# Every group's FFN in two halves of 256 tokens, the first one period earlier

### What is the reference?

```python
# one decoder layer: flow attention (16 heads of 16, causal sums), then
h = layernorm(x + attn @ Wo + bo)
ffn = gelu(h @ W1 + b1) @ W2 + b2           # 256 -> 1024 -> 256
x1 = layernorm(x + layernorm(h + ffn))
# then a routed layer with 8 experts, one for each token (largest logit)
logits = x1 @ router_w.T
h = square(relu(x1 @ expert_fc[e]))         # 256 -> 1024
out = layernorm(x1 + h @ expert_proj[e].T)  # 1024 -> 256
```

### What does the change do?

Every group's FFN is done in two halves. The `h` steps (tokens 0 to 255 of a group, chunks 0 and 1, sums in `po0`) now run for all groups, in the period of the group's own `p` stage, behind the norms of its first two chunks. The `b` steps (chunks 2 and 3, sums in `po1`) run one period later. The addition of the FFN to its input, `b_add`, is split into `b_half` and `b_add`. All matmuls of the first FFN product are thus over 256 columns. The lists of all engines are in a new order; those of TensorE for the repeated periods and for the end are shown, the other lists are left out.

```diff
 PE_ORDER = [
-    ("p_share2", 0), ("b_turn", 0), ("d_count", 0), ("a_proj", 0), ("a_proj", 1), ("b_turn", 1), ("a_proj", 2),
-    ("b_up", 0), ("a_proj", 3), ("a_proj", 4), ("a_proj", 5), ("b_down", 0), ("b_up", 1), ("p_pairs", 0), ("p_kt", 0),
-    ("b_down", 1), ("b_up", 2), ("p_mix", 0), ("a_dots1", 0), ("c_route", 0), ("p_out", 0), ("c_logit", 0),
-    ("b_up", 3), ("p_kt", 1), ("p_pairs", 1), ("b_down", 2), ("p_mix", 1), ("p_out", 1), ("a_share1", 0), ("b_up", 4),
-    ("b_down", 3), ("c_route", 1), ("p_pairs", 2), ("c_logit", 1), ("b_up", 5), ("b_down", 4), ("b_down", 5),
-    ("p_kt", 2), ("b_up", 6), ("p_mix", 2), ("a_dots2", 0), ("p_out", 2), ("c_route", 2), ("p_pairs", 3),
-    ("c_logit", 2), ("p_kt", 3), ("b_up", 7), ("p_mix", 3), ("a_comp", 0), ("p_out", 3), ("b_down", 6),
-    ("c_route", 3), ("c_logit", 3), ("b_down", 7),
+    ("p_share2", 0), ("b_turn", 0), ("d_count", 0), ("a_proj", 0), ("b_turn", 1), ("a_proj", 1), ("a_proj", 2),
+    ("b_up", 0), ("a_proj", 3), ("a_proj", 4), ("a_proj", 5), ("b_up", 1), ("b_down", 0), ("p_kt", 0), ("b_up", 2),
+    ("p_pairs", 0), ("b_down", 1), ("b_down", 2), ("b_up", 3), ("p_mix", 0), ("a_dots1", 0), ("b_down", 3),
+    ("c_route", 0), ("p_out", 0), ("b_up", 4), ("c_logit", 0), ("p_kt", 1), ("p_pairs", 1), ("b_down", 4),
+    ("b_up", 5), ("p_mix", 1), ("p_out", 1), ("b_up", 6), ("a_share1", 0), ("b_down", 5), ("b_up", 7), ("c_route", 1),
+    ("b_down", 6), ("h_turn", 0), ("c_logit", 1), ("p_kt", 2), ("h_turn", 1), ("b_down", 7), ("h_up", 0),
+    ("p_pairs", 2), ("h_up", 1), ("h_down", 0), ("h_up", 2), ("h_down", 1), ("h_up", 3), ("h_down", 2), ("h_down", 3),
+    ("p_mix", 2), ("a_dots2", 0), ("p_out", 2), ("h_up", 4), ("c_route", 2), ("p_pairs", 3), ("c_logit", 2),
+    ("p_kt", 3), ("h_up", 5), ("p_mix", 3), ("a_comp", 0), ("h_down", 4), ("p_out", 3), ("h_up", 6), ("h_down", 5),
+    ("c_route", 3), ("h_up", 7), ("c_logit", 3), ("h_down", 6), ("h_down", 7),
 ]
 
 PE_LAST = [
-    ("b_turn", 7, 0), ("b_turn", 7, 1), ("b_up", 7, 0), ("d_count", 5, 0), ("b_up", 7, 1), ("b_down", 7, 0),
-    ("b_up", 7, 2), ("b_down", 7, 1), ("b_up", 7, 3), ("b_down", 7, 2), ("b_up", 7, 4), ("b_down", 7, 3),
-    ("b_up", 7, 5), ("c_route", 6, 0), ("b_down", 7, 4), ("b_up", 7, 6), ("b_down", 7, 5), ("c_logit", 6, 0),
-    ("b_up", 7, 7), ("b_down", 7, 6), ("c_route", 6, 1), ("b_down", 7, 7), ("m_turn", 0, 0), ("c_logit", 6, 1),
-    ("c_route", 6, 2), ("m_up", 0, 0), ("m_turn", 1, 0), ("c_logit", 6, 2), ("c_route", 6, 3), ("c_logit", 6, 3),
-    ("m_up", 1, 0), ("m_turn", 2, 0), ("d_count", 6, 0), ("m_down", 0, 0), ("c_route", 7, 0), ("m_up", 2, 0),
-    ("m_turn", 3, 0), ("m_down", 1, 0), ("c_logit", 7, 0), ("c_route", 7, 1), ("m_up", 3, 0), ("m_down", 2, 0),
-    ("c_logit", 7, 1), ("c_route", 7, 2), ("c_logit", 7, 2), ("c_route", 7, 3), ("m_turn", 4, 0), ("c_logit", 7, 3),
-    ("d_count", 7, 0), ("m_up", 4, 0), ("m_turn", 5, 0), ("m_down", 3, 0), ("m_up", 5, 0), ("m_down", 4, 0),
+    ("d_count", 5, 0), ("b_turn", 7, 0), ("b_turn", 7, 1), ("b_up", 7, 0), ("b_down", 7, 0), ("b_up", 7, 1),
+    ("b_up", 7, 2), ("b_down", 7, 1), ("b_up", 7, 3), ("c_route", 6, 0), ("b_down", 7, 2), ("c_logit", 6, 0),
+    ("b_up", 7, 4), ("b_down", 7, 3), ("c_route", 6, 1), ("b_down", 7, 4), ("b_up", 7, 5), ("c_logit", 6, 1),
+    ("b_up", 7, 6), ("b_down", 7, 5), ("b_up", 7, 7), ("b_down", 7, 6), ("b_down", 7, 7), ("m_turn", 0, 0),
+    ("c_route", 6, 2), ("m_up", 0, 0), ("c_logit", 6, 2), ("m_turn", 1, 0), ("c_route", 6, 3), ("c_logit", 6, 3),
+    ("m_up", 1, 0), ("d_count", 6, 0), ("m_turn", 2, 0), ("c_route", 7, 0), ("c_logit", 7, 0), ("c_route", 7, 1),
+    ("c_logit", 7, 1), ("c_route", 7, 2), ("c_logit", 7, 2), ("c_route", 7, 3), ("c_logit", 7, 3), ("m_down", 0, 0),
+    ("m_up", 2, 0), ("m_turn", 3, 0), ("m_down", 1, 0), ("m_up", 3, 0), ("d_count", 7, 0), ("m_turn", 4, 0),
+    ("m_down", 2, 0), ("m_up", 4, 0), ("m_down", 3, 0), ("m_turn", 5, 0), ("m_up", 5, 0), ("m_down", 4, 0),
 ]
 
...
-LAG = {"a": 0, "p": 1, "b": 2, "c": 3, "d": 4}
+LAG = {"a": 0, "p": 1, "h": 1, "b": 2, "c": 3, "d": 4}
 
 
 def all_groups(first, order, last, steps):
@@ -337,13 +342,7 @@
         def q_of(g):
             return r2[:].rearrange("p (m c) d -> p m (c d)", m=KT) if g == 1 else qT[:]
 
-        def ffn_chunks(g):
-            return range(NC // 2, NC) if g == 0 else range(NC)
-
-        def ffn_columns(g):
-            return slice(T // 2, T) if g == 0 else slice(0, T)
-
-        HALF = slice(0, T // 2)
+        HALF, REST = slice(0, T // 2), slice(T // 2, T)
 
         xs_d = nc.dram_tensor("routed_rows", [(E * NT + 1) * P, ROW], F32, kind="Internal").ap()
 
@@ -681,7 +680,9 @@
             def half_turn(g, half, m):
                 ev["n1"].wait(pe, g, NC // 2)
                 if m == 0:
-                    pe.wait_ge(w1_scaled, KT + 1)
+                    if g == 0:
+                        pe.wait_ge(w1_scaled, KT + 1)
+                    ev["gelu"].wait(pe, g - 1, FT)
                 else:
                     ev["half_tc"].wait(pe, g, 1)
                 for c in range(NC // 2):
@@ -700,9 +701,11 @@
 
             def half_down(g, half, f):
                 ev["half_gelu"].wait(pe, g, f + 1)
-                if f == 0:
-                    ev["sig"].wait(pe, g + 1, 4)
+                if f == 0 and g == 0:
+                    ev["sig"].wait(pe, 1, 4)
                     pe.wait_ge(tables_in, 16 * 9)
+                elif f == 0:
+                    ev["r2"].wait(pe, g - 1, NC // 2)
                 for c in range(NC // 2):
                     last = nc.tensor.matmul(po0[:, c * D:c * D + D], hT[:, f % 2, chunk(c)], w2[:, f, :],
                                             start=(f == 0 and c == 0), stop=(f == FT - 1), skip_group_check=True)
@@ -711,12 +714,10 @@
             def turn(g, half, m):
                 ev["n1"].wait(pe, g, NC)
                 if m == 0:
-                    ev["gelu"].wait(pe, g - 1, FT)
-                    if g == 0:
-                        ev["half_gelu"].wait(pe, g, FT)
+                    ev["half_gelu"].wait(pe, g, FT)
                 else:
                     ev["n1tc"].wait(pe, g, 1)
-                for c in ffn_chunks(g):
+                for c in range(NC // 2, NC):
                     last = nc.tensor.transpose(pb[:, chunk(c)], n1[:, half, c, chunk(m)], ident[:])
                 last.then_inc(S["n1t"], 1)
 
@@ -726,7 +727,7 @@
                 else:
                     ev["gelu"].wait(pe, g, f)
                 for k in range(KT):
-                    last = nc.tensor.matmul(pb[:, ffn_columns(g)], w1[:, k, chunk(f)], n1T[:, k, ffn_columns(g)],
+                    last = nc.tensor.matmul(pb[:, REST], w1[:, k, chunk(f)], n1T[:, k, REST],
                                             start=(k == 0), stop=(k == KT - 1), skip_group_check=True)
                 last.then_inc(S["w1"], 1)
 
@@ -734,8 +735,9 @@
                 ev["gelu"].wait(pe, g, f + 1)
                 if f == 0:
                     ev["r2"].wait(pe, g - 1, NC)
-                    ev["v"].wait(pe, 1, 4)
-                for c in ffn_chunks(g):
+                    if g == 0:
+                        ev["v"].wait(pe, 1, 4)
+                for c in range(NC // 2, NC):
                     last = nc.tensor.matmul((po0, po1)[c // 2][:, (c % 2) * D:(c % 2) * D + D],
                                             hT[:, f % 2, chunk(c)], w2[:, f, :],
                                             start=(f == 0 and c % 2 == 0), stop=(f == FT - 1),
@@ -934,13 +936,13 @@
 
             def take_h(g, half, m):
                 ev["n1t"].wait(act, g, m + 1)
-                nc.scalar.activation(n1T[:, m, ffn_columns(g)], pb[:, ffn_columns(g)], ACT.Copy)\
+                nc.scalar.activation(n1T[:, m, REST], pb[:, REST], ACT.Copy)\
                     .then_inc(S["n1tc"], 1)
 
             def gelu(g, half, f):
                 ev["w1"].wait(act, g, f + 1)
                 ev["w2"].wait(act, g, f - 1)
-                nc.scalar.activation(hT[:, f % 2, ffn_columns(g)], pb[:, ffn_columns(g)], ACT.Gelu, bias=b1[:, f:f + 1])\
+                nc.scalar.activation(hT[:, f % 2, REST], pb[:, REST], ACT.Gelu, bias=b1[:, f:f + 1])\
                     .then_inc(S["gelu"], 1)
 
             def take_row(g, half, c):
@@ -1345,14 +1347,23 @@
                 ev["r1"].wait(dve, g, c + 1)
                 stats(g, 0, r1[:, c], c)
 
-            def add_h(g, half, _):
+            def add_h(g, chunks, bank_of):
+                for c in chunks:
+                    ev["h1b"].wait(dve, g, c + 1)
+                    ev["g2"].wait(dve, g - 1, c + 1)
+                    nc.vector.tensor_tensor(r2[:, c], bank_of[:, (c % 2) * D:(c % 2) * D + D], h1b[:, half_of(g), c],
+                                            ALU.add).then_inc(S["r2"], 1)
+
+            def half_of(g):
+                return g % 2
+
+            def add_half(g, half, _):
+                ev["half_w2"].wait(dve, g, FT)
```

(58 more changed lines are left out.)

14 lines of the change are left out of this document (6 added, 8 removed), and 13 rows, old and new, of tables (DVE_LAST, POOL_LAST).

### Where does the old version spend its time?

How to read it: one execution, slowest core, us unless ns; L and a number is a source line. 1 busy time by engine, 2 the same in 40 slices (tenths; PEclk the granted TensorE clock), 3 DMA queues, 4 the chain that set the end, 5 groups by cost and what they waited for, 6 DMA issues and landing times.

```text
span 901.9 us, 18877 instructions
## 1 busy us (share of the span) xinstructions
PE 837.7 (93%) x6726; PEld 642.7 (71%) x6727; DVE 587.1 (65%) x1334; ACT 259.0 (29%) x473; POOL 334.0 (37%) x425
## 2 busy tenths in 40 slices
PE   7678998999999999999999798999999999999994
PEld 3366666566666666666666566688899999999994
DVE  7879677878878978978978836255434444444332
ACT  2224413424424424424424213232221122221110
POOL 8221512615814814724724614415322222222222
PEclk9679998999999999999999999998999999999998
DMA  8999993001001001000000000964555555455540
GB/s 256 289 310 320 312 305 101 1 2 48 15 11 48 18 8 48 24 1 25 24 2 25 25 1 19 376 209 152 188 167 181 169 172 179 173 179 174 186 158 0
DMA packets 69715, 110.55 MB, mean 123 GB/s; under 512 B 5261, under 2 KB 54287, under 8 KB 69648
## 3 DMA queue, kind: packets, MB, share of 16 engines
q1 hardware_dynamic: 66240, 101.17, 36.0%
q0 software_dynamic: 3408, 8.46, 2.5%
HBM read 66.94 MB, written 43.58 MB: 123 GB/s over the span
## 4 chain that ended last, share of the span: by engine, by line
PE 87%; DVE 5%; issue 3%; ACT 2%; POOL 1%; DMA 1%; POOLq 0%; DVEq 0%; SPq 0%; ACTq 0%
PE bank L802 15%; PE bank L812 14%; PE bank L729 12%; PE bank L739 11%; PE bank L527 6%; PE bank L661 5%; PE bank L628 4%; PE bank L677 4%; PE bank L533 3%; PE bank L653 2%; PE bank L760 2%; PE bank L551 2%; PE bank L543 2%; DVE cc L1210 2%; PE bank L638 1%
## 5 line engine op out<-in xcount | busy, mean ns | idle before, releaser
L802 PEld LDWEIGHTS bank<-xsT,fc 128*128 128x128 f32 x1248 | 147.9, 195 | 3.3 <-issue 1.7
L802 PE MATMUL bank<-xsT,fc 128*128 128x128 f32 x1248 | 149.0, 279 | 1.0 <-ACT xsT L962 1.0
L1079 POOL TENSOR_TENSOR rstd<-vare,minus_half 128x1 f32<-128x1 f32 x96 | 65.5, 683 | 158.7 <-DVE vare L1326 158.5
L729 PE MATMUL bank<-n1T,w1s 128*128 128x512 f32 (+1 forms) x256 | 117.4, 581 | 1.6 <-ACT n1T L937 1.6
L739 PE MATMUL bank<-w2s,hT 128*128 128x256 f32 x480 | 114.2, 382 | 0.8 <-ACT hT L943 0.8
L969 ACT ACTIVATE relu<-bank 128x512 f32<-128x512 f32 x78 | 46.6, 598 | 212.8 <-PE bank L802 209.0
L739 PEld LDWEIGHTS bank<-w2s,hT 128*128 128x128 f32 x480 | 89.2, 190 | 23.0 <-issue 10.9
L1317 DVE TENSOR_TENSOR sm<-bank,upto 128x512 f32<-128x512 f32 x128 | 79.5, 684 | 31.6 <-PE bank L628 30.4
L812 PE MATMUL bank<-pj,act 128*128 x416 | 94.2, 379 | 0.0
L812 PEld LDWEIGHTS bank<-pj,act 128*128 128x128 f32 x416 | 77.0, 190 | 9.4
L1132 POOL TENSOR_TENSOR mrstd<-mvare,minus_half 128x1 f32<-128x1 f32 x39 | 22.1, 566 | 161.0 <-DVE mvare L1490 161.0
(11 more groups left out here) (212 smaller groups left out, 1385.4 us busy)
## 6 DMA issues: line engine op xcount, KB each, us to landing
fc<-in_fc SPq DMA_DIRECT2D x39, 1024.0 KB, 5.2
routed_rows<-empty SPq DMA_DIRECT2D x64, 520.0 KB, 10.1
pj<-in_pj SPq DMA_DIRECT2D x8, 1024.0 KB, 13.7
xs<-routed_rows SPq DMA_DIRECT2D x39, 130.0 KB, 2.1
x<-in_x SPq DMA_DIRECT2D x8, 512.0 KB, 4.4
xT<-in_xT SPq DMA_DIRECT2D x7, 512.0 KB, 5.5
w1s<-in_w SPq DMA_DIRECT2D x1, 1024.0 KB, 6.8
w2s<-in_w SPq DMA_DIRECT2D x1, 1024.0 KB, 10.3
```

The costliest lines, as they stand in the source:

```text
L729: last = nc.tensor.matmul(pb[:, ffn_columns(g)], w1[:, k, chunk(f)], n1T[:, k, ffn_columns(g)], start=(k == 0), stop=(k == KT - 1), skip_g ...
L802: last = nc.tensor.matmul(h_bank[n][:, chunk(f)], fc[:, s, k, chunk(4 * n + f)], xsT[:, k, :], start=(k == 0), stop=(k == KT - 1))
L1079: nc.gpsimd.tensor_tensor(rstd[:, n, c], vare[:, n, c], minus_half[:], ALU.pow)\
```

### How fast was the old version?

| what | value |
|---|---|
| time, median of 3 runs (lowest to highest) | 895.41 us (894.64 to 896.0) |
| the profiled execution's own time | 903.71 us |
| its span | 901.9 us |
| PE (TensorE matmul) busy | 837.7 us, 93% |
| DVE (VectorE) busy | 587.1 us, 65% |
| POOL (GpSimd) busy | 334.0 us, 37% |
| ACT (ScalarE) busy | 259.0 us, 29% |
| PE's share of the chain that ended last | 87% |

### Faster or slower?

New time over old: 0.9845, so faster.

The changed kernel takes 881.08 us (median of 5 runs, 880.33 to 881.49) against 894.64 us (893.64 to 896.0) of the kernel before, run on the same chip. The ratio is 0.9845, with a 95% interval of 0.9831 to 0.9859: 13.6 us faster.

The account below looks back on a forecast made before the run. TensorE was taken as the bound, busy for 837.7 of 901.9 us. The terms summed as 6 - 4 - 4 - 5 + 3 = -4 us, giving 891 us, with 879 to 901 us in 8 of 10 cases.

Parts of the forecast that it names:

- Shorter matmuls: First FFN product of seven groups: 448 matmuls of 256 columns replace 224 of 512, costing 6 us more.
- Period 2 filled: Stretch from 120 to 160 us: FFN work moved in fills about 4 of 7.2 us of idle TensorE.
- Period 8 filled: Stretches 500 to 520 and 540 to 560 us: moved FFN work fills about 4 us of idle TensorE.
- The end: After the last group's attention: late tiles' places known earlier, 5 us saved; first down product waits for loads, 3 us lost.
- The wait for the experts' loads: First down product at the end: stands still about 3 us, as half the FFN covering the 34 us loads is gone.
- The late tiles: Between 620 and 658 us: late tiles' places known earlier, so idle time and the stop for late rows mostly go, 5 us.

Follow-up runs that it names:

- the trace used: The kernel before, unchanged, profiled a second time: this execution took 895.87 us.

### Why was the prediction wrong?

The prediction gave 891 us, 4 us faster; the time was 881.08 us against 894.64 us, 13.6 us faster (ratio 0.9845, 0.9831 to 0.9859). The side was right and the range of 879 to 901 us held the time, but the gain is more than three times the one forecast. The side was in part luck: the largest step of the sum, at the end, came out the other way, and gains that the sum did not have outweighed it.

The main cause of the 13.6 us is that the new lists of steps save TensorE waiting, in two places of nearly equal size. One is the end: with the old last lists put back, the changed kernel took 887.7 us, 6.6 us more. The other is the repeated periods and the start: that kernel with the old last lists is still 6.4 us faster than the one before (894.1 us), and its trace reaches the last attention output 7.3 us earlier, with an end as long as before (100.3 against 100.4 us up to the sixth expert tile). The move of half an FFN brings nothing by itself.

The sum counted the moved work itself as nought, as it leaves one stretch and enters another. So a term of it has to be compared with the change of a stage less the FFN work that came in or went out. The terms one by one:

- **Shorter matmuls, +6 us forecast, 0 measured.** This term was mis-sized. With only the split of the matmuls into 256 columns, the kernel took 894.15 us against 894.47 us (0.9995, 0.9982 to 1.0008). The error was to divide busy time by the count, and to price 448 matmuls by a group of 32. All matmuls of the split kernel together were busy for 116.2 us, against 117.4 us for the same work before. In the chain of waits both kinds ran at the same pace: four of 512 columns took 1.72 us and eight of 256 columns 1.73 us, 216 ns per 256 columns.
  The page "TensorE: Matmul & The Clock Gate" of the Trainium skill, in its section "Wait — 56ns, not 53.3ns?", gives a start-to-start time proportional to the columns plus about 2.5 ns for each matmul at the higher clock. The unchanged time of the split kernel agrees with so small a cost for each matmul: as an estimate by that figure, 224 more matmul records would cost 0.6 us. The pace is another here: the page has 215.7 ns for 512 columns, and a float32 record of 512 columns took 430 ns in this chain.
- **Period 2 filled, -4 us forecast, -8.6 us measured** (9.5 us of FFN came in, and the period grew by 0.9 us, from 61.9 to 62.8 us; another run with the old lists took 60.9 us for it). The mechanism was right, the size too small: I took 4 of the 7.2 us of idle time that I had read there. With the first group's first half FFN computed a second time in period 2 of the old order, 13.8 us of TensorE work cost 3.0 us (897.67 against 894.66 us). In the changed kernel TensorE's idle time in the period fell from 6.2 to 1.4 us and its busy time grew by only 5.7 us. The busy time of before held waiting of its own. The granted clock was 0.97 there and is 1.00 now; that tails of matmuls which no next one covered make up the rest is my reading and was not tested.
- **Period 8 filled, -4 us forecast, +0.1 us measured.** This step failed, for two reasons. No work enters period 8: half of the last group's FFN comes in and half of the group before goes out, and the traces show 129 FFN records of 256 columns there in both kernels. And the 6.8 us of idle time that I read there were in part an accident of one execution: in a second trace of the unchanged kernel the period took 57.5 instead of 63.1 us, with 4.1 us idle, and in the changed kernel it takes 57.6 us, with 3.8 us idle.
- **The repeated periods, not in the sum, -7.2 us measured** (-8.9 us with the 1.7 us of FFN that came into period 3). This is the step that was missed in the middle. Periods 3 to 7 went from 333.5 to 326.3 us, and they are 326.3 us long with the old last lists too. In each of periods 4 to 7 TensorE was idle for 2.1 to 2.2 us before and 0.3 us after. I had counted the work as equal there and so the time as equal, without looking at the idle time of a period that repeats. The 5.4 us of periods 4 to 7 are the firm part. Period 3 of the old order took 66.2 us in the trace used, and 64.5 us in another run with the same lists up to there.
- **The end, -5 + 3 = -2 us forecast, +6.7 us measured.** This is the largest step that failed. The forecast let the end get shorter by all of the work that leaves it, and by 2 us more. In fact 13.0 us of FFN left it, and it got 6.3 us shorter: 1.8 us ahead of the first down product and 4.5 us behind its start.
  - *The wait for the experts' loads, 3 us forecast.* I saw that the first down product would wait for them, and mis-sized what that costs. In the kernel before the last load landed 46.3 us after the last attention output, and the first down product started 3.2 us later. In the changed kernel they land at 47.2 us. So of the 13.0 us taken out ahead of that product only 1.8 us shorten the stretch; the other 11.2 us go to idle time, to a lower granted clock and to the steps put in their place. With half of the last group's FFN left out in the old order, 13.8 us of work gave 2.2 us. With the old last lists in the changed kernel the wait is 9.2 us in one piece. In the changed kernel it is 0.5 us, because the last group's router steps now stand ahead of that product.
  - *The late tiles, -5 us forecast.* TensorE's idle time behind the first down product's start fell from 3.4 to 1.4 us. The stop of some 3 us for late rows was an accident of the first trace: in the second one of the unchanged kernel TensorE is busy for all of the 20 us there (640 to 660 us). The rest is mainly the router work that moved ahead of the product, which I had not priced: with the old last lists this stretch took 53.2 instead of 46.4 us. I read the move in the diff but not what was put into the hole that it leaves.

Also wrong was the reason behind the whole: that the gain is work moved into idle time. In the old order, taking half of the last group's FFN out of the end gave 2.2 us, and putting half an FFN more into period 2 cost 3.0 us. The move alone is worth nothing there. In all ten traces the last of the experts' loads landed 46.1 to 47.2 us after the last attention output, and work taken from ahead of that point turns into a wait. It pays once other work from behind it is put in its place.

What stays open is how much of the gain in periods 3 to 7 is due to the finer steps and how much to the new order. The waits that went there stood at steps of the attention, the pairs and the router and not at FFN steps, which speaks for the order, but the halves are what is laid between those steps. The new order laid over whole steps took 928.8 us, and half steps laid into the old order took 1011.0 us. Both mappings were my own and both stalled TensorE on ScalarE's results, so neither prices its part alone. The new last order was not tried on the kernel before. There the loads held nothing, so it may bring little, but that is not shown. Nor was the part of the start tested (-2.1 us). The start took 92.7 to 93.6 us in the six traces with the old lists there and 91.5 to 92.6 us in the four with the new ones, 1.2 us less in the mean.

### What carries over to other kernels?

Work taken from ahead of a transfer that pins the next stage is worth only what can be put in its place: look for the first wait on a DMA behind the moved work, for when the transfer lands without the move, and for the steps behind it which do not need it. In a stretch bounded by waits between engines, more matmuls can cost far less than their own duration, and less than the idle time in the trace lets one think (here 3.0 us for 13.8 us of work, with 6.2 us idle); adding the work and timing it is the cheap test. Count the work of each stage before and after a move before a stage is said to be filled. Multiply a saving in a period by the number of periods before calling it small, and take a second profile before an idle stretch of one execution goes into a sum.
